# Dividing the attention features on ScalarE, in PSUM, in 16 small activations a block

### What does this kernel compute?

```python
conv = jnp.einsum('nd,hdf->hnf', x, kernels)                 # H = 2, F = 64
a_self = jnp.einsum('hnf,hf->hn', conv, att_kernels[:, :F])
a_neigh = jnp.einsum('hnf,hf->hn', conv, att_kernels[:, F:])
scores = jax.nn.elu(a_self[:, :, None] + a_neigh[:, None, :], alpha=1.0)
mask = jnp.exp(adj * NEG_BIG) * NEG_BIG
p = jax.nn.softmax(scores + mask[None, :, :], axis=-1)
out = jnp.einsum('hnm,hmf->hnf', p, conv)                    # the softmax's division is done at the end
...
x = _layernorm(x + _L0_gnn_ref(x, adj, ...), axis=-1)
x = _layernorm(x + _L1_gnn_ref(x, adj), axis=-1)             # msg = adj.T @ x over its degree
x = _layernorm(x + _L2_gnn_ref(x, adj, w2), axis=-1)         # x @ w_self + (adj @ x) @ w_agg
x = _layernorm(x + _L3_gnn_ref(x, adj, w3, w3_self), axis=-1)
```

### What was edited?

For the first three blocks, the division of each head is done by ScalarE in place in the PSUM bank, as 8 activations of 128x64 with a scale for each partition, 4 after the exponentials of one unit and 4 after those of the next. VectorE keeps the reciprocal and the addition. The fourth block still multiplies on VectorE. The steps of the block's end are placed anew: the turn of head 1 at unit 8 in place of 7, the takes at 5, 9, 13 in place of 5, 7, 10, and statistics, power, normalisation and low part (`low_part`, L939) two units later each.

```diff
-    POWER_AT = 15
-
-    SUMS_AT, BACK_AT, TAKE_AT, STATS_AT, NORMALISE_AT, LOW_AT = 2, (2, 4, 7), (5, 7, 10), 13, 18, 24
+    POWER_AT = 17
+
+    SUMS_AT, BACK_AT, TAKE_AT, STATS_AT, NORMALISE_AT, LOW_AT = 2, (2, 4, 8), (5, 9, 13), 15, 20, 26
+    SPREAD_AT = 7, 11
...
+            def spread(g, h, i0):
+
+                act.wait_ge(back_made, BACKS * g + h + 2)
+                act.wait_ge(back_taken, BACKS * g + 1)
+                for i in range(i0, i0 + 2):
+                    for c in range(ROUNDS):
+                        sums = ps[:, BACK, (i * ROUNDS + c) * F:(i * ROUNDS + c + 1) * F]
+                        t = c * GT + i
+                        last = nc.scalar.activation(sums, sums, ACT.Copy, scale=rden[:, h, t:t + 1])
+                if i0:
+                    last.then_inc(scaled, 1)
...
+                    for h in range(HEADS):
+                        if n - STOPS[g] - SPREAD_AT[h] in (0, 1):
+                            spread(g, h, 2 * (n - STOPS[g] - SPREAD_AT[h]))
...
                 sums = ps[:, bank, :].rearrange("p (i c f) -> p c i f", i=GT, c=ROUNDS)
-                nc.vector.tensor_tensor(sums, sums, rden[:, h, :].rearrange("p (c i) -> p c i", c=ROUNDS).unsqueeze(3)
-                                        .broadcast_to([P, ROUNDS, GT, F]), ALU.mult).then_inc(scaled, 1)
+                if g == BLOCKS - 1:
+                    shares = rden[:, h, :].rearrange("p (c i) -> p c i", c=ROUNDS)
+                    nc.vector.tensor_tensor(sums, sums, shares.unsqueeze(3).broadcast_to([P, ROUNDS, GT, F]), ALU.mult
+                                            ).then_inc(scaled, 1)
```

### What did one profiled run look like?

The page is one execution under the profiler, slowest core; times in us unless marked ns, Lnnn a source line. Parts: engine busy times, 40 slices in busy tenths (PEclk is TensorE's granted clock), DMA queues, the critical chain, the costliest instruction groups (busy, mean ns, idle before and its releaser), DMA issues.

```text
span 880.6 us, 12205 instructions
## 1 busy us (share of the span) xinstructions
PE 790.8 (90%) x4542; PEld 342.8 (39%) x4542; DVE 533.2 (61%) x913; ACT 462.2 (52%) x661; POOL 459.2 (52%) x332
## 2 busy tenths in 40 slices
PE   6589898988789888998889999999999999999982
PEld 6111222212112121221113888885555554444442
DVE  4799999999999999999995252423112120000017
ACT  2778888779687796877964222121131222221244
POOL 1799999999899998998986011100001000000002
PEclk9799999999999998999999999999999999999996
DMA  9748989998879691540000265649567475574402
GB/s 163 85 63 136 102 98 112 122 149 132 88 153 95 102 115 24 130 110 1 1 0 13 74 182 130 177 110 191 96 139 149 95 161 125 100 172 111 95 0 96
DMA packets 249987, 92.40 MB, mean 105 GB/s; under 512 B 199312, under 2 KB 244048, under 8 KB 249936
## 3 DMA queue, kind: packets, MB, share of 16 engines
q1 hardware_dynamic: 236848, 74.75, 37.7%
q0 software_dynamic: 12672, 16.78, 20.8%
q10 hardware_dynamic: 416, 0.20, 0.1%
HBM read 89.59 MB, written 18.91 MB: 123 GB/s over the span
## 4 chain that ended last, share of the span: by engine, by line
PE 50%; DVE 25%; ACT 9%; issue 8%; POOL 5%; DMA 2%; POOLq 0%; SPq 0%; DVEq 0%; ACTq 0%
PE ps L576 25%; DVE xring L909 16%; PE ps L523 13%; ACT ps L673 7%; DVE ps L902 6%; PE ps L483 4%; POOL xring L389 4%; PE ps L491 2%; DMA xn<-in_x 2%; ACT xn L697 1%; PE ps L611 1%; PE ps L612 1%; PE ps L597 1%; PE ps L598 1%; PE ps L586 1%
## 5 line engine op out<-in xcount | busy, mean ns | idle before, releaser
L389 POOL TENSOR_TENSOR xring<-xring,mring 128x512 f32<-128x512 f32 (+1 forms) x256 | 400.5, 1598 | 20.4 <-DVE xring L909 19.5
L673 ACT ACTIVATE ps<-ea_row,e_bias,sc 128x512 f32<-128x512 f32 (+1 forms) x398 | 339.4, 892 | 87.2 <-DVE xring L909 87.0
L909 DVE SCALAR_TENSOR_TENSOR xring<-ea_row,floor_r,ps 128x1024 f32<-128x1024 f32 x256 | 317.7, 1278 | 6.1 <-DVE ps L902 0.5
L483 PE MATMUL ps<-xring,convx 128*64 128x512 f32 x1024 | 259.2, 628 | 60.5 <-POOL xring L389 54.2
L483 PEld LDWEIGHTS ps<-xring,convx 128*64 128x64 f32 x1024 | 64.1, 139 | 244.4 <-POOL xring L389 137.4
L376 POOL TENSOR_TENSOR rstd<-var,minus_half 128x4 f32<-128x4 f32 (+1 forms) x20 | 22.7, 1136 | 228.0 <-DVE var L931 228.0
L491 PE MATMUL ps<-xring,eb 128*32 128x512 f32 x1024 | 139.9, 619 | 0.0
L523 PE MATMUL ps<-parts_a,stream 128*128 128x257 f16 x1024 | 114.1, 274 | 0.0
L576 PE MATMUL ps<-stream,ea_row 128*128 128x512 fp8e4 x512 | 113.0, 379 | 0.0
L576 PE MATMUL ps<-stream,parts_a 128*128 128x512 fp8e4 x512 | 113.0, 379 | 0.0
L523 PEld LDWEIGHTS ps<-parts_a,stream 128*128 128x128 fp8e4 x1024 | 99.9, 98 | 14.2 <-issue 0.8
(11 more groups left out here) (111 smaller groups left out, 376.0 us busy)
## 6 DMA issues: line engine op xcount, KB each, us to landing
stream<-adj SPq DMA_DIRECT2D x7, 2048.0 KB, 10.2
adj<-in_adj POOLq DMA_DIRECT2D x10, 1024.0 KB, 17.4
adj<-in_adj POOLq DMA_DIRECT2D x10, 512.0 KB, 12.3
ea_row<-a_rows SPq DMA_DIRECT2D x6, 512.0 KB, 5.2
xn<-in_x SPq DMA_DIRECT2D x4, 512.0 KB, 9.1
out<-xn SPq DMA_DIRECT2D x8, 256.0 KB, 2.1
stream<-adj SPq DMA_DIRECT2D x1, 1536.0 KB, 7.7
adj<-in_adj POOLq DMA_DIRECT2D x4, 256.0 KB, 15.2
```

The costliest lines, as they stand in the source:

```text
L389: nc.gpsimd.tensor_tensor(rest, rest, mask_of(n, cols), ALU.mult).then_inc(p_made, 1)
L483: last = nc.tensor.matmul(ps[c * F:(c + 1) * F, 4 + h, :], convx[:, u, h, :], xring[:, n % XB, r * GW:(r + 1) * GW], start=u == 0, stop=u ...
L673: nc.scalar.activation(e_half(h)[:, c0:c1], ea_row[:, b % 2, h, c0:c1], ACT.Exp, bias=e_bias[:, h, u:u + 1], scale=sc[:, h, u:u + 1]).then ...
L909: nc.vector.scalar_tensor_tensor(out=xring[:, n % XB, h * BW:(h + 1) * BW], in0=ea_row[:, b % 2, h, :], scalar=floor_r[:, h, u:u + 1], in1 ...
```

### What were the times without the change?

| what | value |
|---|---|
| time, median of 3 | 881.77 us |
| profiled execution | 882.42 us, span 880.6 us |
| PE busy | 790.8 us (90%) |
| DVE busy | 533.2 us (61%) |
| ACT busy | 462.2 us (52%) |
| POOL busy | 459.2 us (52%) |
| `raw`, L909 DVE x256 | 317.7 us |
| mask product, L389 POOL x256 | 400.5 us |
| exponentials, L673 ACT x398 | 339.4 us |
| DVE, ACT, POOL busy in 56 to 475 us | 408.97, 332.84, 400.36 us of 419 |

### What happened to the run time?

The edit hardly moved the run time (-0.21%).

The changed kernel takes 880.3 us (median of 20 runs), against 881.9 us before in the same comparison: a ratio of 0.9979, 95% interval 0.9971 to 0.9986, or 1.6 us less by the medians. The profiled execution has a span of 878.4 us, against 880.6.

A forecast was written before the change was run, and what follows sets the result against it. VectorE and GpSimd together were taken to bound the attention's loop, with VectorE's path at a block's end counting nearly in full. Terms -4.1 + 4.8 - 1.5 gave about -1 us; leaning faster, it predicted 880.0 us, range 876.5 to 884.0.

The forecast's parts named there:

- The multiplications removed: At a block's end: six multiplications of 0.69 us leave VectorE and pass through GpSimd's larger idle time, about -4 us.
- ScalarE's portions of four activations hold up VectorE: At a block's end: 0.8 us a head left beyond ScalarE's slack delays the next exponentials, +4.8 us for six.
- the cost of one activation: On ScalarE: each small activation estimated at 0.3 us after overlap, so two portions of four take 2.4 us.
- ScalarE's idle time and lead: In a head's two units: ScalarE rests 1.0 us, and its exponentials are early for VectorE by an estimated 0.6 us.
- the slower outcome that was named: ScalarE's activations cost nearly 0.4 us each, holding VectorE up 1.6 us a head, 9.6 against 5.6 saved; about 885.5 us.
- The low part of block 0: VectorE's low part, 5.53 us beside a cast against 3.96 in block 1, meets no cast two units later: -1.5 us.
- leaned to the fast side: On ScalarE: a Copy with no bias pointer may cost under 0.3 us; 0.25 would save another 2.4 us.

### Why was the prediction right, and which of its steps missed?

880.0 us were forecast, 880.3 measured, 0.21% faster than before. The main cause of the gain is the one that was named: VectorE sets the pace at a block's end, and six multiplications left its path. Without any division in the first three blocks the kernel took 877.18 us; with the multiplications, at the same places, 882.75 us. ScalarE's activations then gave about half of that back, and the kernel ends 1.6 us ahead.

- *The multiplications removed, put at 4.1 us, pass through, since GpSimd stands idle there.* Right, and a little small: the distance of VectorE's cuts (one a unit) around the taking of one head's sums fell from 4.45 to 3.71 us, 0.74 and not 0.69, as one pass follows the other by 0.73 us. From block 0's end to block 3's the gain was 4.5 us, by the medians 5.6, and GpSimd's idle time fell by 4.6 us.
- *ScalarE's portions of four activations hold up VectorE, put at +4.8 us.* The mechanism was right, the term was too large: 2.6 us by the ratios (0.9979 with the portions, 0.9949 without), 2.2 us in VectorE's loop. The step that was mis-sized is the cost of one activation, put at 0.3 us from one of 128 columns in SBUF with two pointers; it took 0.195 (four in 0.78 us). ScalarE's idle time and lead, put at 1.6 us for two portions, was about right, since the two take 1.56 us and VectorE was held up by 0.19. By that working the portions would cost nothing at 0.195 us each. What they did cost is about 0.3 us a head, in the unit of the second portion and in that of the addition, and two waits that are told below.
- With the activations split in two, 1.36 us a portion, the same slack no longer covered them, and the kernel took 888.17 us: the slower outcome that was named, 885.5 us with a portion of 1.6 us, is real and steeper than it was priced.
- The ScalarE page of the Trainium skill ("ScalarE: Activation LUTs", section "What ACT_TABLE_LOAD costs") puts a bare activation at 186 ns and 0.833 ns a column, 93 ns more for each pointer operand, and an overlap of 93 ns from one to the next; by it one of these would take 332 ns and step by 239 ns, an estimate. The trace has 277 ns for one and 195 for a step, both below it, and for 128 columns in SBUF with two pointers it has 479 ns, which is also the estimate by the page. In its section "🔬 ACT is a hardware spline evaluator" the same page has PSUM as the faster destination for ScalarE; no run here puts the two side by side.
- *The low part of block 0 (VectorE's pass at `LOW_AT`), two units later, meets no cast and gives back 1.5 us.* This step failed. No cast was issued beside it, and it took 5.20 us, not 3.96: 0.3 us less than before, like those of the other blocks. With only the places moved the kernel took 882.75 against 882.16 us, no measurable difference. What makes it long is what GpSimd still has to do. The cast's issue keeps GpSimd for 1.56 us, and the two units do not make that up: GpSimd had mask products for another 4.12 us when the low part of block 0 began, and for 2.60 us in block 1, and both low parts ended 1.1 us behind the last product. With GpSimd at rest, in block 3, the low part took 1.23 us. The times of the trace add up to this; no run left the cast out or moved it.
- The Trainium skill's page "SBUF — State Buffer", section "🔬 SBUF: two separate sides", has a port pair that a VectorE instruction with both inputs in SBUF and a GpSimd instruction that reads SBUF cannot hold at once: the one that starts first keeps it for its whole instruction, and the other waits. That one waits for the other agrees with the trace; but VectorE's low part waited through all of GpSimd's queued products, and not through one.

That the total came this close is in part luck, because misses cancelled. The terms add up to -0.8 us, about 881 us; the forecast of 880.0 leaned to the fast side because an activation might be cheaper than 0.3 us, and it was. In the profiled loop, from the first division to the last unit of the attention, the time fell from 309.5 to 307.3 us. The terms there were -4.7 us for the multiplications, +0.3 for the places and +2.2 for the portions, -2.2 in all, where -4.1, -1.5 and +4.8 had been put: ScalarE's cost was put 2.6 us too high, the 1.5 us from the low part did not come, and the multiplications brought 0.6 more. By the medians the terms are -5.6 for the multiplications, +0.6 for the places, and +3.1 for the portions (880.3 less 877.18, from two comparisons): -1.9 in all, against -1.6 measured.

Not foreseen was that it matters in which units head 1 is divided. With head 1's division one unit earlier, and statistics, normalisation and low part back at their units of before, the kernel took 879.04 us, 1.3 less than the changed one, though the intervals of the two ratios overlap. In the traces its loop is 1.24 us shorter. Some of that is a portion that falls into time in which ScalarE had to wait anyway.

What stays open: in the changed kernel VectorE stood still for 0.46 and 0.45 us between a cut and the pass behind it, in blocks 0 and 2, and not in block 1. The trace names only VectorE's own cut. It was not ScalarE, whose exponentials for the pass had ended about 0.5 us before it, and not TensorE, which had been done with the buffer of the ring for over 10 us. With only the places moved these waits were 0.21 and 0.20 us, with the activations split in two 0.46 and 0.45 again; with the late steps put back or the division left out they were not there.

### What carries over to other kernels?

Work moved to a second engine that waits for the first in every unit costs little up to that engine's slack in the unit where it lands, and its full price beyond: four activations of 0.195 us a unit nearly fitted, and with eight of 0.17 in their place the kernel lost 12 times 0.6 us more. Put such portions into the units that the first engine lengthens by its own extra work, for there the second one waits anyway. Price a small activation by one of its own kind of operands, not by a larger one with more pointers. And where an instruction is long because another engine is at work, ask how much that engine still has to do, and not only what it does beside it: a cast whose issue ended 5.6 us before the low part still made it 1.5 us longer.

### What did the runs show of the hardware?

A VectorE pass over 1024 columns with both inputs in SBUF (the low part) took 1.23 us alone and 3.66 to 5.53 us beside GpSimd's mask products, with and without a cast being issued. In the kernels before and after, each one beside them ended 1.08 to 1.10 us behind the last product that GpSimd had to do, and the products kept their length.

About the end of the pause of 3.5 us that this makes for TensorE at the low part of block 2, the granted clock fell to 1.2 GHz for a while in all six profiled executions. How long it stayed there differed between executions of nearly the same kernel: the mean granted clock from 461 to 466 us was 0.56 in the changed kernel and 0.92 with the division left out, and TensorE ended 4.34 and 3.20 us behind GpSimd.
